# Two of layer 0's four product tiles in three fp32r passes, their products kept in layer 0's PSUM bank

**Profile.** The page is one execution under the profiler, slowest core; times in us unless marked ns, Lnnn a source line. Parts: engine busy times, 40 slices in busy tenths (PEclk is TensorE's granted clock), DMA queues, the critical chain, the costliest instruction groups (busy, mean ns, idle before and its releaser), DMA issues.

```text
span 889.5 us, 13353 instructions
## 1 busy us (share of the span) xinstructions
PE 854.1 (96%) x3482; PEld 648.2 (73%) x3482; DVE 749.0 (84%) x2296; ACT 658.0 (74%) x2200; POOL 721.7 (81%) x452
## 2 busy tenths in 40 slices
PE   0699999999999999999999999999999999999998
PEld 0267777777777777777777777777777777777874
DVE  0457898898988999888998989888989889899883
ACT  2187778777877788777878778777888778777752
POOL 6779988988888888888888888888887767777770
DMA  8770632016330442206330253305411063300000
GB/s 186 158 160 4 154 74 60 15 23 138 71 72 3 98 96 42 68 4 157 70 72 3 49 111 72 72 4 124 98 41 36 11 143 69 69 1 1 1 1 0
DMA packets 41521, 58.51 MB, mean 66 GB/s; under 512 B 22148, under 2 KB 29668, under 8 KB 37349
## 3 DMA queue, kind: packets, MB, share of 16 engines
q1 hardware_dynamic: 36869, 55.07, 27.1%
q0 software_dynamic: 4096, 2.11, 1.9%
q10 hardware_dynamic: 480, 0.49, 0.2%
HBM read 54.49 MB, written 3.15 MB: 65 GB/s over the span
## 4 chain that ended last, share of the span: by engine, by line
PE 94%; POOL 2%; DMA 1%; ACT 1%; issue 1%; DVE 0%; ACTq 0%; SPq 0%
PE vec_sums L671 13%; PE vec_sums L672 13%; PE vec_sums L673 13%; PE act_sums L671 13%; PE act_sums L673 13%; PE act_sums L672 13%; PE ps L661 12%; POOL emb L248 2%; PE ps L665 1%; PE vec_sums L775 1%; DMA x_shift<-x_rows 1%; ACT scaled L415 0%; PE ps L654 0%; DMA emb<-table,ids_sb 0%; DMA bases_sb<-bases 0%
## 5 line engine op out<-in xcount | busy, mean ns | idle before, releaser
L415 ACT ACTIVATE scaled<-act_sums,xs 128x128 f32<-128x128 f32 x2048 | 585.0, 369 | 170.8 <-PE act_sums L673 170.1
L587 DVE SCALAR_TENSOR_TENSOR cur<-vec_sums,xs,cur 128x128 f32<-128x128 f32 x1920 | 522.7, 341 | 38.3 <-PE vec_sums L673 36.7
L260 POOL TENSOR_TENSOR scaled<-scaled 128x1024 f32<-128x1024 f32 x192 | 461.0, 2401 | 96.1 <-ACT scaled L415 90.5
L671 PE MATMUL vec_sums<-w_lo,cur_hi 128*128 128x512 f32 x512 | 251.2, 491 | 0.3 <-DVE cur L587 0.3
L671 PE MATMUL act_sums<-w_lo,cur_hi 128*128 128x512 f32 x512 | 201.5, 394 | 2.9 <-DVE cur_lo L534 1.5
L672 PE MATMUL vec_sums<-w_hi,cur_hi 128*128 128x512 f32 x512 | 200.3, 391 | 0.0
L673 PE MATMUL vec_sums<-w_hi,cur_lo 128*128 128x512 f32 x512 | 200.1, 391 | 0.0
L673 PE MATMUL act_sums<-w_hi,cur_lo 128*128 128x512 f32 x512 | 199.8, 390 | 0.0
L672 PE MATMUL act_sums<-w_hi,cur_hi 128*128 128x512 f32 x512 | 199.5, 390 | 0.0
L248 POOL DMA_INDIRECT emb<-table,ids_sb x128 | 122.9, 960 | 34.7 <-issue 25.3
L661 PE MATMUL ps<-z,w 128*128 128x512 f32 x256 | 130.4, 592 | 2.0 <-DVE z L521 2.0
(11 more groups left out here) (69 smaller groups left out, 310.7 us busy)
## 6 DMA issues: line engine op xcount, KB each, us to landing
x_shift<-x_rows SPq DMA_DIRECT2D x128, 256.0 KB, 5.0
x_four<-x_rows SPq DMA_DIRECT2D x124, 64.0 KB, 2.0
x_shift<-x_rows SPq DMA_DIRECT2D x93, 64.0 KB, 5.2
x_rows<-xt SPq DMA_DIRECT2D x21, 128.0 KB, 2.2
emb<-table,ids_sb POOLq DMA_INDIRECT x128, 2.5
scaled<-w SPq DMA_DIRECT2D x4, 512.0 KB, 6.6
wt<-W_top SPq DMA_DIRECT2D x2, 512.0 KB, 6.0
x_rows<-xt SPq DMA_DIRECT2D x3, 96.0 KB, 2.1
```

The source lines that it names most:

```text
L260: nc.gpsimd.tensor_tensor(total, total, halves[:, n], ALU.add).then_inc(part_added, 1)
L415: last = nc.scalar.activation(scaled[:, p % 2, q, e % 2, i * MAPS:(i + 1) * MAPS], act_sums[:, j % ACT_BANKS, i * MAPS:(i + 1) * MAPS], AC ...
L587: nc.vector.scalar_tensor_tensor(out=cur1[:, c % 2, e, :], in0=vec_sums[:, unit % VEC_BANKS, i * MAPS:(i + 1) * MAPS], scalar=factor(c, QU ...
L671: nc.tensor.matmul(bank, hi, w1_lo[:, maps], start=True, stop=False)
```

**Timings so far.**

- median of three runs: 891.25 us
- the profiled execution: 891.34 us, span 889.5 us, granted clock 1.00
- PE busy: 854.1 us (96%)
- DVE (VectorE) busy: 749.0 us (84%)
- ACT (ScalarE) busy: 658.0 us (74%)
- POOL (GpSimd) busy: 721.7 us (81%)
- chain that ended last: PE 94%, POOL 2%, DMA, ACT and issue 1% each
- one step (fp32 tile 0 of one strip to that of the next): 405.44 to 431.00 us: 25.56 us
- ACT scales one bank (4 instructions): 1.14 us

**Computes.**

```python
# e: [512, 32, 32], gathered rows of 32 embedding tables
x0 = prev = e
for W in (filter_0, filter_1):          # [1, 1024, 128], [1, 4096, 128]
    z = einsum('bhd,bmd->bhmd', x0, prev).reshape(b, h * m, d)
    cur = relu(einsum('bpd,pn->bnd', z, W[0]))
    prev = cur; outs.append(cur)
z = sum(concatenate(outs, axis=1), axis=-1)           # [512, 256]
h = concatenate([z, dense_ctx], axis=1)
h = maximum(h @ W_top1 + b_top1, 0); h = maximum(h @ W_top2 + b_top2, 0)
y = h @ W_top3
```

**Change tried.** Two of the four tiles (2 and 3) are split into a high and a low fp32r part and multiplied in three fp32r passes, from strip 2 on. ScalarE takes the high part and VectorE the low part. The products of these tiles, one at a time, and of the far rows are written into the bank `ps0` and read there; tiles 0 and 1 stay in fp32. The pieces of VectorE's work move between m = 0 and m = 3, the four tiles move to slots 9 to 12, and the turn goes to slot 8, through `ps_four`, one step earlier. `h1` and `h2` of the tower share memory with `x_shift`.

```diff
-PIECES = 3
+PIECES = 4
+WHOLE = 2
+SPLIT = ST - WHOLE
+PLAIN_STRIPS = 2
-TILE_SLOTS = (7, 8, 10, 11)
+TILE_SLOTS = (9, 10, 11, 12)
+SPLIT_HIGH_SLOTS = (6, 8)
-TURN_SLOT = 3
+TURN_SLOT = 8
-FAR_HIGH_SLOT = 7
+FAR_HIGH_SLOT = 4
...
+        def far_whole(a):
+            return z[0:FAR_ROWS, FAR, :] if a < PLAIN_STRIPS else ps0[0:FAR_ROWS]
...
+            def split_high(a, t):          # ScalarE
+                act.wait_ge(l0_done, a)
+                act.wait_ge(z_ready, PIECES * a + 3 + t)
+                nc.scalar.copy(z_hi[:, t], ps0[:]).then_inc(z_hi_ready, 1)
...
             def product(a, piece):         # VectorE; piece 0 is tiles 0 and 1, piece 1 the far rows
...
+                    t = 1 + WHOLE + piece - 2
+                    if a >= PLAIN_STRIPS:
+                        if piece == 2:
+                            dve.wait_ge(far_ready, a + 1)
+                        else:
+                            dve.wait_ge(z_lo_ready, SPLIT * (a - PLAIN_STRIPS) + 1)
+                    nc.vector.tensor_tensor(z[:, t] if a < PLAIN_STRIPS else ps0[:], x_shift[:, s, t], ps_four[:],
                                             ALU.mult).then_inc(z_ready, 1)
+
+            def split_low(a, t):
+                dve.wait_ge(z_hi_ready, SPLIT * (a - PLAIN_STRIPS) + t + 1)
+                nc.vector.scalar_tensor_tensor(out=z_lo[:, t], in0=ps0[:], scalar=1.0, in1=z_hi[:, t].bitcast(F32),
+                                               op0=ALU.mult, op1=ALU.subtract).then_inc(z_lo_ready, 1)
...
                     if a + 2 < STRIPS:     # VectorE's step, after the chain of each m
-                        if m < PIECES:
-                            product(a + 2, m)
-                        if m == 4:
+                        elif m == 0:
+                            product(a + 2, 0)
+                            product(a + 2, 1)
+                        elif m == 1:
                             far_low(a + 2)
+                            product(a + 2, 2)
+                        elif m == 2:
+                            split_low(a + 2, 0)
+                            product(a + 2, 3)
+                        elif m == 3:
+                            split_low(a + 2, 1)
...
             def layer1(a, t):              # TensorE
-                pe.wait_ge(z_ready, PIECES * a + (1, 1, 3, 3)[t])
+                if a >= PLAIN_STRIPS:
+                    if t == 0:
+                        pe.wait_ge(z_lo_ready, SPLIT * (a - PLAIN_STRIPS + 1))
...
+                if a < PLAIN_STRIPS or t < WHOLE:
+                    nc.tensor.matmul(ps0[:], w0[:, t, :], z[:, 1 + t, :], start=(t == 0), stop=False)
+                else:
+                    n = t - WHOLE
+                    nc.tensor.matmul(ps0[:], w0_lo[:, n], z_hi[:, n], start=False, stop=False)
+                    nc.tensor.matmul(ps0[:], w0_hi[:, n], z_hi[:, n], start=False, stop=False)
+                    nc.tensor.matmul(ps0[:], w0_hi[:, n], z_lo[:, n], start=False, stop=False)
```

More of the change, by code:

```diff
@@ L126, in build_cin_tower @@
         z = sb("z", [P, 1 + ST, COLS])
+        z_hi = sb("z_hi", [P, SPLIT, COLS], F32R)
+        z_lo = sb("z_lo", [P, SPLIT, COLS], F32R)
+        w0_hi = sb("w0_hi", [P, SPLIT, MAPS], F32R)
+        w0_lo = sb("w0_lo", [P, SPLIT, MAPS], F32R)
         far = sb("far", [3 * FIELDS, COLS], F32R)
@@ L144, in build_cin_tower @@
         bt2 = sb("bt2", [P, M2])
-        h1 = sb("h1", [P, M1, B])
-        h2 = sb("h2", [P, M2, B])
+        h1 = x_shift[:, 0, 1:1 + M1]
+        h2 = x_shift[:, 1, 1:1 + M2]
         y_sb = sb("y_sb", [1, B])
@@ L154, in build_cin_tower @@
         w1_raw = scaled[:, 1].rearrange("p q b n -> p (q b n)")
-        far_whole = z[0:3 * FIELDS, FAR, :]
+        def far_whole(a):
+            return z[0:FAR_ROWS, FAR, :] if a < PLAIN_STRIPS else ps0[0:FAR_ROWS]
         DONE = (TILES - 1) * ROWS
@@ L185, in build_cin_tower @@
         z_ready = sem("z_ready")
+        w0_split_high = sem("w0_split_high")
+        w0_split = sem("w0_split")
+        z_hi_ready = sem("z_hi_ready")
+        z_lo_ready = sem("z_lo_ready")
         far_hi_ready = sem("far_hi_ready")
@@ L233, in turned_in @@
         def turned_in(a):
-            t, k = divmod(a + PER_TILE - 1, PER_TILE)
+            t, k = divmod(a + PER_TILE, PER_TILE)
             return t if k == 0 and 0 < t < TILES else None
         def turn_bank(first, last):
-            return act_sums[:, 0] if (first, last) == (0, 1) else ps0[:]
+            return act_sums[:, 0] if (first, last) == (0, 1) else ps0[:] if first else ps_four[:]
         block = ctx.enter_context(nc.Block())
@@ L358, in _ @@
             for a in range(2, STRIPS):
-                turn = turned_in(a - 3)
+                turn = turned_in(a - 4)
                 if turn is not None:
@@ L421, in copy_four @@
                 s = a % 2
+                if turned_in(a - 3) is not None:
+                    act.wait_ge(x_copied, turned_in(a - 3) + 2)
                 act.wait_ge(four_in[s], (a // 2 + 1) * FOUR_DMAS * DMA)
@@ L431, in far_high @@
                 act.wait_ge(z_ready, PIECES * a + 2)
-                nc.scalar.copy(far[:], far_whole).then_inc(far_hi_ready, 1)
+                nc.scalar.copy(far[:], far_whole(a)).then_inc(far_hi_ready, 1)
+            def split_high(a, t):
+                act.wait_ge(l0_done, a)
+                act.wait_ge(z_ready, PIECES * a + 3 + t)
+                nc.scalar.copy(z_hi[:, t], ps0[:]).then_inc(z_hi_ready, 1)
             def step(a):
@@ L441, in step @@
                         take_xs((a + 2) // PER_TILE, XS_SLOTS.index(slot))
-                    if slot == TURN_SLOT and turn is not None:
+                    if slot == TURN_SLOT + 1 and turn is not None:
                         copy_x(turn)
@@ L445, in step @@
                         far_high(a + 2)
+                    if slot in SPLIT_HIGH_SLOTS and PLAIN_STRIPS <= a + 2 < STRIPS:
+                        split_high(a + 2, SPLIT_HIGH_SLOTS.index(slot))
                     if a == -1 and slot == FIRST_FOUR_SLOT:
@@ L458, in _ @@
             nc.scalar.copy(w0_far[:], w0_far_raw[:]).then_inc(w0_high, 1)
+            act.wait_ge(w0_ready, 2)
+            nc.scalar.copy(w0_hi[:], w0[:, WHOLE:ST]).then_inc(w0_split_high, 1)
             for i in range(W1_PARTS):
@@ L504, in _ @@
         def _(dve):
-            near = [slice(1, 1 + ST // 2), slice(1 + ST // 2, 1 + ST)]
+            near = slice(1, 1 + WHOLE)
             def product(a, piece):
@@ L515, in product @@
                         dve.wait_ge(far_ready, a)
-                if piece == 1:
-                    nc.vector.tensor_tensor(z[0:FAR_ROWS, FAR], x_shift[0:FAR_ROWS, s, FAR], ps_four[0:FAR_ROWS],
+                    nc.vector.tensor_tensor(z[:, near], x_shift[:, s, near],
+                                            ps_four[:].unsqueeze(1).to_broadcast([P, WHOLE, COLS]),
+                                            ALU.mult).then_inc(z_ready, 1)
+                elif piece == 1:
+                    if a >= PLAIN_STRIPS:
+                        dve.wait_ge(acc0_done, a)
+                    nc.vector.tensor_tensor(far_whole(a), x_shift[0:FAR_ROWS, s, FAR], ps_four[0:FAR_ROWS],
                                             ALU.mult).then_inc(z_ready, 1)
                 else:
-                    tiles = near[piece // 2]
-                    nc.vector.tensor_tensor(z[:, tiles], x_shift[:, s, tiles],
-                                            ps_four[:].unsqueeze(1).to_broadcast([P, ST // 2, COLS]),
+                    t = 1 + WHOLE + piece - 2
[5 more added lines that the diff above has]
+                    nc.vector.tensor_tensor(z[:, t] if a < PLAIN_STRIPS else ps0[:], x_shift[:, s, t], ps_four[:],
                                             ALU.mult).then_inc(z_ready, 1)
+            def split_low(a, t):
+                dve.wait_ge(z_hi_ready, SPLIT * (a - PLAIN_STRIPS) + t + 1)
+                nc.vector.scalar_tensor_tensor(out=z_lo[:, t], in0=ps0[:], scalar=1.0, in1=z_hi[:, t].bitcast(F32),
+                                               op0=ALU.mult, op1=ALU.subtract).then_inc(z_lo_ready, 1)
             def far_low(a):
@@ L527, in far_low @@
                 low = slice(2 * FIELDS, 3 * FIELDS)
-                nc.vector.scalar_tensor_tensor(out=far[low], in0=z[low, FAR, :], scalar=1.0, in1=far[low].bitcast(F32),
+                nc.vector.scalar_tensor_tensor(out=far[low], in0=far_whole(a)[low], scalar=1.0, in1=far[low].bitcast(F32),
                                                op0=ALU.mult, op1=ALU.subtract).then_inc(far_ready, 1)
@@ L600, in step @@
                     if a + 2 < STRIPS:
-                        if m < PIECES:
-                            product(a + 2, m)
-                        if m == 4:
-                            far_low(a + 2)
+                        if a + 2 < PLAIN_STRIPS:
+                            if m < PIECES:
+                                product(a + 2, m)
+                            if m == 4:
```

(31 more changed lines are left out.)

**Effect.** Slower: a run takes 7.9% more time than it did.

The kernel after takes 961.22 us (median, 960.79 to 962.06), against 891.33 us for the kernel before on the same chip: ratio 1.0786, 95% interval 1.0773 to 1.0799. It is 70 us slower, 2.3 us in each of the 30 changed steps.

A forecast was written before the change was run, and what follows sets the result against it. TensorE, busy 96% of the span, was taken to bound the kernel. Waits of 2.8 us less 0.4 us saved gave 2.4 us a step, +72 us over 30 steps; forecast 961 us, range 930 to 980.

The forecast's parts named there:

- two waits on TensorE: In each changed step, TensorE waits 1.5 us for slot 8's bank and 1.3 us more at tile 0 in slot 9.
- The bank of slot 8: Slot 8 on TensorE waits 1.5 us for its bank, freed by VectorE's m = 2 chain, which ends at 432.5.
- Tile 0 in slot 9: Tile 0 waits for VectorE's second low part, ending at 436.5; TensorE would be there at 435.2: 1.3 us more.
- The sum: Per changed step, 2.8 us of waits less 0.4 us saved is 2.4 us; 30 times, +72 us.
- Its low end: The range's lower limit, 930 us, said to stand for half of the waits being absorbed.
- The saving: On TensorE, three fp32r passes (0.68 us) replace an fp32 tile (0.88): 0.20 a tile, 0.40 a step, 12 us.
- The rival: ScalarE and VectorE run ahead in steady state, both waits vanish, about 880 us; chance of faster by over 0.2%: 0.09.

**Why the prediction was right.**

The prediction was slower, 961 us, from two waits on TensorE that VectorE's early work would make. The kernel takes 961.22 us. Both waits are there, in the places and nearly in the sizes said. That the number fits to 0.3 us is luck: several small errors cancel.

- **The main cause is where VectorE's added work stands in the step.** A step has 16 slots on TensorE. The far rows' product, their low part (far_low), the product of tile 2 and a wait for ScalarE come ahead of the chain that frees the bank of slot 8, and both low parts of the tiles ahead of tile 0 in slot 9. TensorE had almost no waits inside a step before (0.3 us in all for banks) and now waits 30.8 us for banks and 31.1 us for low parts. With the far rows' high and low parts moved to the later half, their product in SBUF, the tiles' high parts one slot earlier and the tiles one slot later, the kernel takes 896.47 us, against 890.68 us for the kernel before beside it. All passes and parts are still made, and tiles 2 and 3 still go through the one PSUM bank: moving work, without removing any, took away 65 us of the 70.
- **The bank of slot 8.** Said: 1.5 us late. Measured: 1.17 us in the step looked at, plus 0.11 us for starting again, which the prediction did not have. Far_low was put at 0.95 us and took 0.69; its operand now lies in PSUM, and with both operands in SBUF it took between 0.68 and 2.83 us. The product of tile 2 was put at 0.60 us and took 0.73 to the next start. And the bank of slot 8 is free after the next to last instruction of the chain, 0.11 us before its end. In seven of the 30 steps a sum over a finished tile (1.07 us) comes first and the bank of slot 6 is late too, by 0.73 us in one of them; the prediction did not have that either.
- **The bank does not make the wait of slot 8.** With the products of both tiles and of the far rows in SBUF and the order kept, slot 8 was still 1.53 us late in the step looked at.
- **Tile 0 in slot 9.** Said: 1.3 us late. Measured: 1.35, plus 0.09 for starting again. The tile does not need the low part. It is fp32, and its matmul waits because it opens the bank that holds the product of tile 3 until the low part is taken. So this deadline is the price of keeping the products in that bank. What the wait would be with the products in SBUF, the order kept and tile 0 set free of the low part was not run.
- **The sum.** 2.8 us of loss a step were said, 2.72 measured in one step. The prediction's own terms give 891 + 72 = 963 us, not 961. Its low end does not follow from them either: half of the waits absorbed would leave 1.0 us a step, or 921 us, and the range starts at 930.
- **The saving.** Said: 0.88 us for an fp32 tile, 0.68 for three fp32r passes, 12 us in all. The passes took 0.68 us. The Trainium skill, FP8 and Floating Point Precision, section TensorE Precision Notes, states that true fp32 is four passes through the array; the trace agrees, with 0.88 us beside four matmuls at 0.226, which are 0.90. The saving was never seen as a net gain: no kernel run here was faster than the kernel before.
- **The rival.** That VectorE and ScalarE would run ahead in steady state and hide both waits did not happen. In the step looked at, the path back from tile 0 goes through far_low to the far rows' high part on ScalarE and from there to TensorE's sum of slot 4. So the two engines hang on TensorE and cannot run ahead of it; VectorE waited for that high part 24 times, 14.7 us in all. VectorE's products of the step began 4.23 us after slot 0 (456.95 against 452.72), as before, 4.24 us (424.36 against 420.12).
- **The high and low parts alone are not it.** With tiles 2 and 3 left in fp32 and the rest as after, the kernel still took 928.53 us. Nor is the amount of VectorE's work: with the products in SBUF, the work placed later and tile 0 not waiting for a low part, VectorE was busy 827.8 us instead of 780.2 and the kernel took 901.77 us.

**What to carry to other kernels.**

When one engine is without gaps, added work on another is not priced by that engine's idle share but by its place: write down, slot by slot, when the last buffer must be free and when the neighbour will have freed it, with durations from the timeline. VectorE at 81 to 84% busy cost 70 us because its idle time lay behind the deadline and the new work ahead of it. A buffer that is used twice in a step brings a deadline of its own: here an fp32 tile waited 1.35 us for a low part that it does not read, because both use one bank. And moving the consumer later gains only until the next buffer's deadline: with only the four tiles moved one slot later the kernel took 933.27 us, 28 us less, of the 40 that the wait was worth, as part of it came back as a wait for a bank.

**What the runs showed of the hardware.**

- A VectorE subtraction of 128x512 with both operands in SBUF took 0.67 us alone and up to 3.29 us beside GpSimd's sums of SBUF tensors, 1.88 us on average in the run that went through SBUF in the early slots. With one operand in PSUM all 60 took 0.68 us. The instruction differs between the two (tensor_tensor and scalar_tensor_tensor), but that is not the reason: far_low as a scalar_tensor_tensor of two SBUF operands also took up to 2.83 us. The Trainium skill, SBUF — State Buffer, section Who interferes with whom, says that a VectorE instruction with two SBUF inputs contends with a GpSimd instruction that reads SBUF, and that such contention is an exclusive lock. The trace agrees: in one step the low part took 0.67 us alone and 3.25 us beside GpSimd's sums, which is near one such sum (2.41 us) and its own 0.67 together. Going through layer 0's PSUM bank thus protects the low parts; this is a benefit of the change that the prediction did not see.
- TensorE pays for a wait twice: after each of the 37 waits for a bank in the kernel after, the next matmul started 0.33 to 0.34 us later instead of 0.23.
- The run through SBUF in the early slots had a mean granted clock of 0.959, with TensorE standing up to 3.7 us at a time and busy 84% of the span; all others had 1.00, with single waits of up to 1.2 us inside a step. After a wait of 3.65 us that ended at 241.66 the granted clock was 0.50 until 244.60, the 1.2 GHz level, and an fp32 tile and the two matmuls behind it took 2.73 us from start to start. After a wait of 3.64 us that ended at 526.51 it stayed at 1.00, and the same took 1.42 us. Why the one fell and the other did not stays open. As an estimate, the mean clock accounts for at most 0.041 x 1073.8 = 44 us, and the run is 118 us longer than the kernel after.
